# Gate bias product as one rounded matmul over 72 rows, router weights as one operand

### What is the reference?

```python
w = softmax(feat @ Wr + br)                      # feat: 3125 x 256, Wr: 256 x 8
h = relu(bn(einsum('bfd,edh->bfeh', x, W1) + b1))
h = relu(bn(einsum('bfeh,ehk->bfek', h, W2) + b2))
y = einsum('bfeh,ehd->bfed', h, Wo) + bo         # bo: 8 x 256
out = einsum('bfed,fe->bfd', y, w)               # so w @ bo is one of its terms
```

### What was edited?

`bo` is laid out over 72 rows: its rounded part in rows 0 to 7 and 32 to 39, the rest of it in rows 64 to 71, zeros between. The gates get the same 72 columns: the gate (rounded when its transpose is copied), the gate less its rounded part, and the gate again. So one fp32r matmul sums all three products of parts. For the router, the two parts of `Wr` stand side by side, 16 columns, and each of the two activation parts is multiplied by both; VectorE adds the two groups of eight.

```diff
+TERMS = 64 + NE
...
-    bo_sb = sb("bo_sb", [NE, D])
+    bo3 = sb("bo3", [TERMS, D], F32R)
-    gateT = sb("gateT", [NE, BT * T])
-    gate = [sb(f"gate{n}", [128, BT, NE]) for n in range(2)]
+    gateT = sb("gateT", [TERMS, BT * T], F32R)
+    gate = [sb(f"gate{n}", [128, BT, TERMS]) for n in range(2)]
+    gate_hi = sb("gate_hi", [128, BT, NE], F32R)
-    wr_hi = sb("wr_hi", [128, HALF, NE], F32R)
-    wr_lo = sb("wr_lo", [128, HALF, NE], F32R)
+    wr2 = sb("wr2", [128, HALF, 2, NE], F32R)
...
-        sp.dma_start(bo_sb[:, :], bo).then_inc(s_const_in, 16)
+        sp.wait_ge(s_bo_zero, 1)
+        for r in range(0, TERMS, 32):
+            sp.dma_start(bo_f[r:r + NE, :], bo).then_inc(s_const_in, 16)
...
         sp.wait_ge(s_early, 2)
+        sp.wait_ge(s_bo_lo, 2)
...
+        p.memset(bo_f[:, :], 0.0).then_inc(s_bo_zero, 1)
+        for n in range(2):
+            p.memset(gate[n][:, :, :], 0.0).then_inc(s_gate_zero, 1)
...
+        pool.wait_ge(s_bo_hi, 1)
+        p.tensor_tensor(bo_f[64:TERMS, :], bo_f[64:TERMS, :], bo3[64:TERMS, :].bitcast(F32), ALU.subtract).then_inc(s_bo_lo, 1)
+        pool.wait_ge(s_bo_lo, 1)
+        p.tensor_copy(bo3[64:TERMS, :], bo_f[64:TERMS, :]).then_inc(s_bo_lo, 1)
+        pool.wait_ge(s_bo_lo, 2)
...
-        act.wait_ge(s_const_in, 48)
-        a.activation(wr_hi[:, :, :], wr_f[:, :, :], ACT.Copy).then_inc(s_wr_hi, 1)
+        act.wait_ge(s_const_in, 80)
+        a.activation(bo3[:, :], bo_f[:, :], ACT.Copy).then_inc(s_bo_hi, 1)
+        a.activation(wr2[:, :, 0, :], wr_f[:, :, :], ACT.Copy).then_inc(s_wr_hi, 1)
...
-            a.activation(gateT[:, 0:n * T], psN[0:NE, 1, 0:n * T], ACT.Copy).then_inc(s_gateT_sb, 1)
+            a.activation(gateT[:, 0:n * T], psN[0:TERMS, 1, 0:n * T], ACT.Copy).then_inc(s_gateT_sb, 1)
...
                 for f in range(HALF):
-                    last = three(psN[:, 0, t * NE:(t + 1) * NE], hnT_hi[par][:, f, ts], hnT_lo[par][:, f, ts],
-                                 wr_hi[:, f, :], wr_lo[:, f, :], False, f == 0, f == HALF - 1)
+                    for i, h in enumerate((hnT_hi[par], hnT_lo[par])):
+                        last = q.matmul(psN[:, 0, t * 2 * NE:(t + 1) * 2 * NE], h[:, f, ts],
+                                        wr2[:, f, :, :].rearrange("p a e -> p (a e)"), start=f + i == 0, stop=f + i == 2)
...
-                last = q.transpose(psN[0:NE, 1, t * T:(t + 1) * T], gate[par][:, t, :], ident[:, :])
+                last = q.transpose(psN[0:TERMS, 1, t * T:(t + 1) * T], gate[par][:, t, :], ident[:, :])
...
+            pe.wait_ge(s_bo_lo, 2)
             pe.wait_ge(s_gateT_sb, k + 1)
             for t in range(n):
-                last = q.matmul(psN_f[:, t * D:(t + 1) * D], gateT[:, t * T:(t + 1) * T], bo_sb[:, :], start=True, stop=True)
+                last = q.matmul(psN_f[:, t * D:(t + 1) * D], gateT[:, t * T:(t + 1) * T], bo3[:, :], start=True, stop=True)
...
-            chain(v.tensor_tensor(lg, psN[:, 0, 0:n * NE].rearrange("p (t e) -> p t e", e=NE),
-                                  br_bc[:, :].unsqueeze(1).broadcast_to([128, n, NE]), ALU.add))
+            both = psN[:, 0, 0:n * 2 * NE].rearrange("p (t a e) -> p t a e", a=2, e=NE)
+            chain(v.tensor_tensor(lg, both[:, :, 0, :], br_bc[:, :].unsqueeze(1).broadcast_to([128, n, NE]), ALU.add))
+            chain(v.tensor_tensor(lg, lg, both[:, :, 1, :], ALU.add))
...
-            v.tensor_tensor(gate[par][:, 0:n, :], logit[:, 0:n, :], lsum[:, 0:n].unsqueeze(2).broadcast_to([128, n, NE]),
-                            ALU.mult).then_inc(s_gate, 1)
+            dve.wait_ge(s_gate_zero, 2)
+            g = gate[par][:, 0:n, 0:NE]
+            chain(v.tensor_tensor(g, logit[:, 0:n, :], lsum[:, 0:n].unsqueeze(2).broadcast_to([128, n, NE]), ALU.mult))
+            chain(v.tensor_copy(gate_hi[:, 0:n, :], g))
+            v.tensor_copy(gate[par][:, 0:n, 64:TERMS], g)
+            v.tensor_tensor(gate[par][:, 0:n, 32:32 + NE], g, gate_hi[:, 0:n, :].bitcast(F32), ALU.subtract).then_inc(s_gate, 1)
```

More of the change, by code:

```diff
@@ L169, in build_inside @@
     LIVE = (NT * D + HALF * BT * T + BT * D) * 4
+    bo_f = pre_sb("bo_f", [TERMS, D])
     ldst = pre_sb("ldst", [G, 3 * ROW])
@@ L250, in build_inside @@
     s_wr_hi, s_wr_lo = sem("s_wr_hi"), sem("s_wr_lo")
+    s_bo_zero, s_bo_hi, s_bo_lo, s_gate_zero = sem("s_bo_zero"), sem("s_bo_hi"), sem("s_bo_lo"), sem("s_gate_zero")
     s_early = sem("s_early")
@@ L428, in _ @@
             p.tensor_scalar(xb, xb, -FINITE_MAX, FINITE_MAX, ALU.max, ALU.min).then_inc(s_x_clean, 1)
+        pool.wait_ge(s_bo_hi, 1)
[3 more added lines that the diff above has]
+        pool.wait_ge(s_bo_lo, 2)
         pool.wait_ge(s_wr_hi, 1)
-        p.tensor_tensor(wr_lo[:, :, :], wr_f[:, :, :], wr_hi[:, :, :].bitcast(F32), ALU.subtract).then_inc(s_wr_lo, 1)
+        p.tensor_tensor(wr2[:, :, 1, :], wr_f[:, :, :], wr2[:, :, 0, :].bitcast(F32), ALU.subtract).then_inc(s_wr_lo, 1)
         far = general(pool)
```

### What did one profiled run look like?

The page is one execution under the profiler, slowest core; times in us unless marked ns, Lnnn a source line. Parts: engine busy times, 40 slices in busy tenths (PEclk is TensorE's granted clock), DMA queues, the critical chain, the costliest instruction groups (busy, mean ns, idle before and its releaser), DMA issues.

```text
span 1391.5 us, 15753 instructions
## 1 busy us (share of the span) xinstructions
PE 1134.4 (82%) x5120; PEld 839.5 (60%) x5120; DVE 814.5 (59%) x2108; ACT 414.2 (30%) x681; POOL 804.0 (58%) x825
## 2 busy tenths in 40 slices
PE   1663777677787889865889889989989999999798
PEld 0552343443444344322378878878878887888687
DVE  7933447546354364333657847856757775785644
ACT  0441010110101000000134444445444534545655
POOL 3405777777777777746777737646646673650000
PEclk9996676876758655656599999989999999999989
DMA  4006444444444334325333333232232232321000
GB/s 131 1 8 191 136 135 147 149 133 135 133 133 133 105 114 119 109 76 141 114 103 99 99 96 99 84 103 84 85 116 76 85 106 76 91 69 39 0 12 12
DMA packets 69583, 134.85 MB, mean 97 GB/s; under 512 B 14479, under 2 KB 44246, under 8 KB 69502
## 3 DMA queue, kind: packets, MB, share of 16 engines
q0 software_dynamic: 37632, 102.81, 25.6%
q1 hardware_dynamic: 31870, 31.02, 7.1%
HBM read 120.74 MB, written 13.03 MB: 96 GB/s over the span
## 4 chain that ended last, share of the span: by engine, by line
PE 37%; POOL 19%; DVE 15%; issue 11%; DMA 9%; ACT 8%; DVEq 0%; SPq 0%; ACTq 0%; POOLq 0%
POOL ring L457 18%; PE psH L760 14%; PE psE L713 11%; DMA ring<-table,srcs 8%; PE psY L760 6%; ACT hid L572 4%; DVE onehot L1088 3%; PE psH L640 2%; ACT hid_hi L575 2%; DVE agg L1112 1%; PE psN L760 1%; DVE hid_lo L1259 1%; DVE acc L1336 1%; PE psN L785 1%; PE psN L732 1%
## 5 line engine op out<-in xcount | busy, mean ns | idle before, releaser
L457 POOL DMA_INDIRECT ring<-table,srcs x784 | 774.8, 988 | 368.5 <-issue 213.5
L713 PE MATMUL psE<-ring,onehot 128*128 128x256 f32 x1568 | 567.0, 493 | 150.4 <-DMA ring<-table,srcs 129.9
L713 PEld LDWEIGHTS psE<-ring,onehot 128*128 128x128 f32 x1568 | 329.6, 235 | 376.6 <-issue 257.5
L1259 DVE TENSOR_TENSOR hid_lo<-hid,hid_hi 128x512 fp32r<-128x512 f32 (+1 forms) x224 | 140.6, 634 | 190.6 <-ACT hid_hi L575 190.4
L572 ACT ACTIVATE hid<-psH,hid_b,hid_s 128x512 f32<-128x512 f32 (+1 forms) x224 | 162.3, 725 | 227.7 <-PE psH L760 210.1
L1112 DVE SCALAR_TENSOR_TENSOR agg<-psE,mask_lo,agg 128x256 f32 x112 | 54.0, 482 | 288.1 <-PE psE L713 286.2
L1088 DVE TENSOR_SCALAR onehot<-iota,dm,ew 128x128 f32<-128x128 f32 x784 | 217.3, 360 | 7.7 <-PE psE L713 7.4
L760 PE MATMUL psY<-w_hi,hid_hi 128*128 128x256 f32 x400 | 123.2, 308 | 17.7 <-DVE hid_lo L1259 17.7
L575 ACT ACTIVATE hid_hi<-hid 128x512 fp32r<-128x512 f32 (+1 forms) x224 | 131.1, 585 | 7.1
L760 PE MATMUL psY<-w_hi,hid_lo 128*128 128x256 f32 x400 | 115.2, 288 | 0.0
L760 PE MATMUL psY<-w_lo,hid_hi 128*128 128x256 f32 x400 | 115.1, 288 | 0.0
(11 more groups left out here) (198 smaller groups left out, 1054.9 us busy)
## 6 DMA issues: line engine op xcount, KB each, us to landing
ring<-table,srcs POOLq DMA_INDIRECT x784, 2.8
acc<-in_L_ffn_W SPq DMA_DIRECT2D x16, 256.0 KB, 4.3
hn<-in_x SPq DMA_DIRECT2D x6, 512.0 KB, 8.3
table<-agg SPq DMA_DIRECT2D x6, 512.0 KB, 5.3
resid<-hc SPq DMA_DIRECT2D x5, 512.0 KB, 3.2
table<-t2st SPq DMA_DIRECT2D x5, 512.0 KB, 3.1
acc<-in_L_ffn_Wo SPq DMA_DIRECT2D x8, 256.0 KB, 4.2
acc<-in_x SPq DMA_DIRECT2D x4, 512.0 KB, 7.0
```

Source lines behind the costliest of these rows:

```text
L457: p.indirect_dma_start(ring[:, n % RING, :], None, table[layer], bass.IndirectOffsetOnAxis(ap=srcs[:, col:col + 1], axis=0)).then_inc(s_ga ...
L713: q.matmul(psE[:, m % 2, 0:D], onehot[:, n % RING, :], ring[:, n % RING, :], start=c == 0, stop=c == C - 1).then_inc(s_used, 1)
L1259: v.tensor_tensor(hid_lo[l][:, m, 0:w], hid[:, m, 0:w], hid_hi[l][:, m, 0:w].bitcast(F32), ALU.subtract).then_inc(s_hid_lo, 1)
```

### How fast was the old version?

| | |
|---|---|
| median of 3 runs | 1391.5 us (1389.78 to 1399.25) |
| the profiled execution | 1393.37 us, its span 1391.5 us |
| PE busy | 1134.4 us (82%), 5120 matmuls |
| DVE busy | 814.5 us (59%), 2108 instructions |
| ACT busy | 414.2 us (30%), 681 instructions |
| POOL busy | 804.0 us (58%), 825 instructions |
| granted TensorE clock, whole span | 0.834 |
| experts' stage, 700 to 800 us | PE busy 90.13 us of 100, granted clock 0.98 |
| experts' stage, 1100 to 1200 us | PE busy 95.08 us of 100, granted clock 0.95 |

### Did it help?

Change in run time: -1.5%.

| | before | changed |
|---|---|---|
| median | 1390.64 us (1389.61 to 1399.25) | 1373.67 us (1370.79 to 1373.81) |
| ratio, 95% interval | | 0.9849 (0.9813 to 0.9886) |
| profiled execution, its span | 1393.37 us, 1391.5 us | 1373.6 us, 1371.8 us |
| PE busy | 1134.4 us, 5120 matmuls | 1101.1 us, 5045 matmuls |
| DVE busy | 814.5 us, 2108 instructions | 817.2 us, 2136 instructions |

The kernel became 1.5% faster. In the table PE is TensorE and DVE is VectorE. PE lost 75 matmul records, 50 of the router and 25 of the bias product; DVE gained 28 instructions, four for each block.

What follows compares the result with a forecast made beforehand. The prediction took TensorE to bound the kernel from 700 us on. Its terms, 6.7 + 8.1 - 1.5 = 13.3 us saved, gave about 1378 us, range 1371 to 1386.

Steps and rivals of the forecast that it cites:

- What bounds the kernel: From 700 us on: TensorE's products and edge matmuls hold most of the chain of waits, router and bias products on it.
- The router, 6.7 us: Router matmuls go from 150 to 100, 16 columns costing the same as 8; a third of 20.1 us goes, 6.7 us.
- The bias product, 8.1 us: Bias product: 25 rounded matmuls replace 50 float32 records, taking 4.3 us instead of 12.4 us, so 8.1 us go.
- The clock: Router matmuls now running at the low rate are worth more than average, up to 10 us for the 50.
- VectorE's extra operations, 1.5 us: Gates: four more VectorE operations per block, 0.19 us each; first block loses about 0.8 us, others perhaps 0.1 us each.
- The setup, nothing: First 110 us: the extra setup work lies beside longer work and was given no cost.
- The strongest way to a slower time: Around the router, thinner work leaves one more expert in seven blocks at the low clock, some 3.5 us each: 1402.5 us.

### Why the prediction's main mechanism held and its outcome did not

The main cause of the measured outcome is work taken off TensorE (PE) where it bounds the kernel. In the two traces, with times from one start to the next summed over the seven experts' blocks, the bias product with its neighbours lost 10.4 us and the router's matmuls 5.9 us. Each part put in alone confirms it: the rounded bias product alone made the blocks 9.2 us shorter and the kernel 7.4 us faster (1385.68 against 1393.1 us), the narrow router alone 8.4 us and 7.9 us (1385.22 us). A further 6.1 us in the trace came from a higher granted clock between the router and the bias product. The rest of the blocks lost 2.1 us, and the start of the experts' stage came 4.7 us later, which leaves the 19.7 us between the two spans.

The prediction took 13.3 us off, to 1378 us, with a slightly higher chance for "within 1%" (0.49) than for "faster" (0.47). Measured were 1373.67 us and a ratio of 0.9849 (0.9813 to 0.9886), so faster by over 1%. Its time lay 4 us off and its range held the result; the outcome it ranked first did not come. Two steps failed: the bias product's term was too small (8.1 us; its stretch lost 10.4), and the clock was left out of the sum (6.1 us in the trace). Its sum of 0.96% stood so near 1% that these decided. Timed a second time, the same change gave 12.8 us and 0.99 (0.9839 to 0.9961), so part of the miss may be the spread between timings.

- **What bounds the kernel** was right: TensorE was said to set the pace from 700 us on, and both parts alone shortened the blocks by about their work, as above.
- **The router, 6.7 us**, on the ground that 16 columns cost as much as 8, was right: at the high clock 24 matmuls of 8 columns hold 2.60 us and 16 of 16 columns 1.70 us, 0.108 and 0.106 us each, and the stretches fell by 5.9 us, in a repetition of the changed kernel by 6.8. The Trainium skill, "TensorE: Matmul & The Clock Gate", in "LDWEIGHTS (loading the stationary operand)", gives a weight load as its columns divided by 1.2 in ns, 107 ns for 128 by estimate. If the load sets the pace, the trace agrees at the high clock, where weight loads (PEld) are busy for 1.70 of those 1.70 us. At the low one it does not: in the last block before the change (granted clock 0.50) 18 router matmuls took 3.69 us, 0.205 us each.
- **The bias product, 8.1 us**, is the term mis-sized. The prediction took 50 records for 25 and stopped at the product itself. Its own stretches fell from 12.14 to 3.90 us, 8.2 us, as forecast; but the edge products ahead of it lost 1.4 us and the output product of expert 0 behind it 0.7 us, 10.4 us together, and about the same in each of the five traces that have the rounded product. The wait list of the weight loads of the kernel before, from 700 us on, has a pause of 0.3 us ahead of the float32 bias product and another ahead of the output product behind it, in each of the seven blocks (us in total, times, longest):

```profile
PEld psY L760 <- issue: 2.3, 7, 0.3
PEld psN L785 <- issue: 2.2, 7, 0.3
```

  The list of the changed kernel has neither row. That these pauses are the 2.1 us is likely but not shown apart.
- **The clock** is the term left out. The prediction said the low rate "can also help", put a price only on the router matmuls themselves, and left it out of the sum. The gain lay behind the router, between its matmuls and the bias product: with no matmul taken away there, these stretches fell from 83.4 to 77.3 us, and to 78.7 us in a repetition. 2.2 of the 6.1 us are in the twelve matmuls directly behind the router (0.4 us in the repetition), 3.3 in two rows of expert matmuls behind the gate transposes. That thin matmuls (8 or 16 columns each) bring on the low clock directly behind them is supported by widening them: with the kernel's old bias product and 100 router matmuls, going from 16 to 128 columns took those twelve matmuls, over seven blocks, from 25.9 to 19.5 us, the whole of the stretches from 84.1 to 71.2 us and the kernel from 1385.22 to 1377.97 us (ratios to the kernel before 0.9951 and 0.9874, their intervals just overlapping). What brings on the low clock behind the transposes is open.
- **VectorE's extra operations, 1.5 us**, were too dear: no matmul waited for the gates afterwards (0.7 us before), and weight loads waited 1.1 us, as before.
- **The setup, nothing**, was not refuted. Early in the kernel the first gather starts at 118.26 us instead of 115.73, behind a row of 16 matmuls that took 3.69 us and now takes 5.27. With the router's product computed twice and the same setup it starts at 115.65 us; with the wide router and the old bias product, so without the added setup, at 120.27 us. So the added setup work does not cause it. The experts' stage began at 703.87 us in the trace of before and at 706.3 to 710.6 us in all seven others, whatever they changed; with one trace of the kernel before, the 4.7 us cannot be given to the change.
- **The strongest way to a slower time**, one more expert in each block at the low clock, 1402.5 us, did not come: the clock went the other way.

What stays uncertain is how much of the clock's share is lasting. The narrow router alone measured 0.9951 and the rounded bias product alone 0.9973, together 0.9924 by multiplication. The change measured 0.9849 the first time and 0.99 (0.9839 to 0.9961) the second, which still holds 0.9924. Two of the four middle blocks (the second to the fifth, of four tiles) had fast first halves, under 3 us for the twelve matmuls directly behind the router, in each trace of the changed kernel, not the same two, and none with the narrow router alone, though its router matmuls are the same.

The traces narrow it down. In some blocks PE waits between the output product and the router's matmuls; in others the output product ran partly at the low clock, ended later, and no wait is left. With 16 router matmuls of 16 columns, all three middle blocks without that wait were fast, and of the nine with a wait of 0.8 us or more only one was. In the third block without a wait, 16 such matmuls left 2.8 us for the first halves in both traces, 24 of 8 columns 4.4 us in both, and 32 of 16 columns 4.1 us. With 128 columns 6 of 7 blocks with the wait were fast. So the thin row and a wait ahead of it seem to add up; this is read from the traces, no run changed the wait.

### What carries over to other kernels?

On a stage that TensorE bounds, count a removed matmul by the distance from one start to the next (here 0.108 us for a thin one at the high clock, with 8 or 16 columns) and not by its duration of 276 ns, and look at the neighbours as well: the bias product's own stretches gave 8.2 us, the stretch around it 10.4. Then look at the granted clock of the stretches behind the place that changes; where a row of thin matmuls precedes a low clock, more columns for each cost almost nothing and may give back more than fewer matmuls do. When a sum lies at the bound between two outcomes, the terms left out decide, so give the larger chance to the side on which they fall. And where timings of one kernel differ by as much as the effect, time the change a second time before explaining the last per cent: here it gave 17.0 us and then 12.8 us.

### What did the runs show of the hardware that was not expected?

The granted clock fell behind a stretch in which PE had not been idle at all. In the fifth block of the kernel before, the output product and then the router's 24 matmuls of 8 columns keep PE busy for 7.0 us without a pause (the last wait, 2.1 us, stands ahead of the output product); in the 4.4 us behind, also fully busy, the granted clock is 0.61 of full speed. The row of the output product (stretch and length; busy us of PE, PEld, DVE, ACT, POOL, then granted clock):

```profile
1140.10:1144.50 4.40, 4.40 (x25) 4.40 (x26) 4.40 (x13) 1.34 (x2) 3.48 (x4) 0.61 0.41 114
```

So the profile's busy share doesn't tell that the clock is safe. The low level there is 1.2 GHz, the high one 2.4 GHz; twelve matmuls with some neighbours took 4.4 us at the mixture and 2.8 us at the high level. With the narrow router alone the clock behind its 16 matmuls was 0.61 as well, after a wait of 0.8 us ahead of them; with the same wait and the same matmuls 128 columns wide it was 1.00.

The Trainium skill, "TensorE: Matmul & The Clock Gate", in "HAM oscillation — how this bites in real kernels", tells of the low clock as what waits between bursts of matmuls bring, and advises, for a product with few rows, to order the loop so that PE stays busy or to pad it to 512 or more. Widening the thin matmuls helped here, and 128 columns were enough in 7 of 8 middle blocks. The traces agree in part on the waits: 0.8 us or more of waiting stood ahead of the router's matmuls in most slow blocks, but in the fifth block of the kernel before there was none.

A router matmul cost 0.108 to 0.115 us with 128 columns and 0.106 to 0.113 us with 16, both at the high clock in blocks of four tiles (1.73 to 1.84 and 1.70 to 1.81 us for 16).
